# Second attention: ACT takes the row sums of all 512 tiles from its exponentials, DVE folds none

### What is the reference?

```python
xn = _layernorm(x, axis=-1)
x = x + _L1_attn_ref(xn, ...) + _L1_ffn_ref(xn, ...)

def _L1_attn_ref(x, w_in, b_in, w_out, b_out):
    x_proj = (x @ w_in.T + b_in).reshape(b, l, h, -1)
    q, k, v = jnp.split(x_proj, 3, axis=-1)
    att = jnp.einsum('blhd,bmhd->blmh', q, k) * scale
    att = jax.nn.softmax(att, axis=2)
    opt = jnp.einsum('blmh,blhd->blhd', att, v).reshape(b, l, d)
    return opt @ w_out.T + b_out
```

### Which lines change?

ACT gives `accum_out` with every exponential of the second attention and DVE's fold is gone. DVE keeps its wait for the tile's release at each tile. ACT's wait for the folds on every second tile is gone, and from head 8 on it waits at each tile for the weights of the group before last. `dve_weigh` has no wait of its own for the sums.

```diff
-def sum_by_act(n, i):
-    s = n % H * NT + i
-    return n < HEADS - H and 12 <= s < 104 and s % 4 == 1
...
         def act_exp1(act, o, n, i):
             tile = o.filled(act, ("qk1", n, i))
-            if n:
-                if i % 2 == 0:
-                    act.wait_ge(summed, FOLDS[NT * (n - 1) + i + 2])
-            elif i == 0:
+            if n >= 2 * GROUP:
+                act.wait_ge(w_done, n // GROUP - 1)
+            elif n == 0 and i == 0:
                 act.wait_ge(pv_done, CHG * (GROUPS - 1) + CH)
-            if sum_by_act(n, i):
...
-                nc.scalar.activation(EX[i // 2][:, i % 2, :], tile, ACT.Exp, scale=SCALE1
-                                     ).then_inc(o.release(("qk1", n, i)), 1)
-
-        def dve_fold(dve, o, n, i):
-            o.emptied(dve, ("qk1", n, i))
-            if not sum_by_act(n, i):
-                tile = EX[i // 2]
-                nc.vector.scalar_tensor_tensor(
-                    out=tile[:, i % 2, 0:N // 2], in0=tile[:, i % 2, 0:N // 2], scalar=1.0,
-                    in1=tile[:, i % 2, N // 2:N], op0=ALU.mult, op1=ALU.add,
-                    accum_out=den[n // GROUP % 2][:, n % GROUP, i:i + 1]).then_inc(summed, 1)
-
-        def dve_weigh(dve, u, sums_ready, count):
+            nc.scalar.activation(EX[i // 2][:, i % 2, :], tile, ACT.Exp, scale=SCALE1,
+                                 accum_out=den[n // GROUP % 2][:, n % GROUP, i:i + 1]
+                                 ).then_inc(o.release(("qk1", n, i)), 1)
+
+        def dve_weigh(dve, u):
             side, b = u % 2, u // PER_BATCH
-            dve.wait_ge(sums_ready, count)
...
-                        dve_fold(dve, o, n, i)
+                        o.emptied(dve, ("qk1", n, i))
```

More of the change, by code:

```diff
@@ L69 @@
 ROUTED_JOBS = FIRST_JOBS + SHARED // JOBS
-def sum_by_act(n, i):
-    s = n % H * NT + i
-    return n < HEADS - H and 12 <= s < 104 and s % 4 == 1
-FOLDS = [0]
-for tile_number in range(HEADS * NT):
-    FOLDS.append(FOLDS[-1] + (not sum_by_act(tile_number // NT, tile_number % NT)))
 RING = 3
@@ L1125, in act_exp1 @@
             tile = o.filled(act, ("qk1", n, i))
-            if n:
-                if i % 2 == 0:
-                    act.wait_ge(summed, FOLDS[NT * (n - 1) + i + 2])
-            elif i == 0:
+            if n >= 2 * GROUP:
+                act.wait_ge(w_done, n // GROUP - 1)
+            elif n == 0 and i == 0:
                 act.wait_ge(pv_done, CHG * (GROUPS - 1) + CH)
-            if sum_by_act(n, i):
[L1132 to L1135, removed]
-                                     ).then_inc(o.release(("qk1", n, i)), 1)
-            else:
-                nc.scalar.activation(EX[i // 2][:, i % 2, :], tile, ACT.Exp, scale=SCALE1
-                                     ).then_inc(o.release(("qk1", n, i)), 1)
-        def dve_fold(dve, o, n, i):
-            o.emptied(dve, ("qk1", n, i))
-            if not sum_by_act(n, i):
-                tile = EX[i // 2]
-                nc.vector.scalar_tensor_tensor(
-                    out=tile[:, i % 2, 0:N // 2], in0=tile[:, i % 2, 0:N // 2], scalar=1.0,
-                    in1=tile[:, i % 2, N // 2:N], op0=ALU.mult, op1=ALU.add,
-                    accum_out=den[n // GROUP % 2][:, n % GROUP, i:i + 1]).then_inc(summed, 1)
-        def dve_weigh(dve, u, sums_ready, count):
+            nc.scalar.activation(EX[i // 2][:, i % 2, :], tile, ACT.Exp, scale=SCALE1,
+                                 accum_out=den[n // GROUP % 2][:, n % GROUP, i:i + 1]
+                                 ).then_inc(o.release(("qk1", n, i)), 1)
+        def dve_weigh(dve, u):
             side, b = u % 2, u // PER_BATCH
-            dve.wait_ge(sums_ready, count)
             nc.vector.reciprocal(wsum[side][:], den[side][:]).then_inc(inv_done, 1)
@@ L1310, in general1 @@
             if which == "dve":
-                dve_weigh(eng, u, g1_exp, GROUP * NT * (u + 1))
+                dve_weigh(eng, u)
         SUMS_AT, EXPERTS_AT = 8, 8
@@ L2022, in fast @@
                         if i == NT - 1 and n % GROUP == GROUP - 1:
-                            dve_weigh(dve, n // GROUP, summed, FOLDS[NT * (n + 1)])
+                            dve_weigh(dve, n // GROUP)
                 dve_keep_end(dve, o, B - 1)
```

### Where does the old version spend its time?

How to read it: one execution, slowest core, us unless ns; L and a number is a source line. 1 busy time by engine, 2 the same in 40 slices (tenths; PEclk the granted TensorE clock), 3 DMA queues, 4 the chain that set the end, 5 groups by cost and what they waited for, 6 DMA issues and landing times.

```text
span 1606.2 us, 21365 instructions
## 1 busy us (share of the span) xinstructions
PE 1143.2 (71%) x7855; PEld 447.9 (28%) x7882; DVE 1280.6 (80%) x2310; ACT 1450.8 (90%) x783; POOL 422.6 (26%) x273
## 2 busy tenths in 40 slices
PE   4487787753888879778878675776667667676665
PEld 2132223320424424424424311321222123122112
DVE  6887887981898898798798697857887787868776
ACT  3699999971799999999999999999799888979996
POOL 5174351145023023023023210231231212111200
PEclk8598998975999999999999897899999999989998
DMA  3842543211241221121121321151231023020001
GB/s 93 240 127 59 163 130 102 63 29 47 63 151 44 53 60 50 41 61 50 41 61 47 79 64 35 47 120 33 95 72 33 20 104 77 25 98 25 24 25 53
DMA packets 104020, 112.70 MB, mean 70 GB/s; under 512 B 41684, under 2 KB 75988, under 8 KB 103909
## 3 DMA queue, kind: packets, MB, share of 16 engines
q1 hardware_dynamic: 98484, 99.27, 22.6%
q0 software_dynamic: 4464, 11.09, 2.5%
q10 hardware_dynamic: 960, 0.89, 0.2%
HBM read 66.52 MB, written 44.70 MB: 69 GB/s over the span
## 4 chain that ended last, share of the span: by engine, by line
ACT 59%; DVE 18%; PE 11%; issue 8%; another core or an unknown queue 2%; POOL 1%; DMA 1%; SPq 0%; DVEq 0%; ACTq 0%; POOLq 0%
ACT scores L623 21%; ACT scores L612 20%; ACT exp L1138 12%; DVE scores L587 6%; DVE exp L1145 6%; PE pvb L568 3%; ACT exp L1134 2%; PE ring L553 2%; PE ring L1114 1%; PE ring L833 1%; ACT ht L872 1%; ACT L623 1%; ACT L612 1%; PE aux L1023 1%
## 5 line engine op out<-in xcount | busy, mean ns | idle before, releaser
L587 DVE TENSOR_SCALAR scores<-ring 128x1024 f32<-128x1024 f32 x512 | 589.6, 1214 | 66.7 <-PE ring L553 31.9
L612 ACT ACTIVATE scores<-scores 128x8192 f32<-128x8192 f32 x60 | 417.5, 7021 | 51.7 <-DVE scores L587 43.0
L1138 ACT ACTIVATE exp<-ring 128x1024 f32<-128x1024 f32 x443 | 424.3, 1284 | 38.6 <-PE ring L1114 37.4
L623 ACT ACTIVATE scores<-scores 128x8192 f32<-128x8192 f32 x64 | 445.8, 7020 | 0.2
L1145 DVE SCALAR_TENSOR_TENSOR exp<-exp 128x512 f32<-128x512 f32 x443 | 333.8, 775 | 104.3 <-ACT exp L1138 101.2
L1114 PE MATMUL ring<-stk 128*128 128x512 bf16 x997 | 306.8, 391 | 139.1 <-ACT exp L1138 113.5
L568 PE MATMUL pvb<-scores,val 128*9 128x256 f32 x4096 | 334.7, 396 | 96.7 <-issue 54.8
L553 PE MATMUL ring<-stk 64*128 64x512 bf16 x1024 | 211.1, 409 | 87.1 <-DVE scores L587 65.9
L1114 PEld LDWEIGHTS ring<-stk 128*128 128x128 bf16 x1024 | 66.7, 99 | 355.7 <-ACT exp L1138 261.2
L553 PEld LDWEIGHTS ring<-stk 64*128 64x128 bf16 x1024 | 49.9, 93 | 321.5 <-DVE scores L587 227.8
L568 PEld LDWEIGHTS pvb<-scores,val 128*9 128x9 f32 x4096 | 68.4, 89 | 233.1 <-issue 229.4
(11 more groups left out here) (234 smaller groups left out, 1184.4 us busy)
## 6 DMA issues: line engine op xcount, KB each, us to landing
stk<-stack SPq DMA_DIRECT2D x192, 192.0 KB, 2.8
stack<-qp SPq DMA_DIRECT2D x7, 768.0 KB, 4.3
stack<-kp SPq DMA_DIRECT2D x7, 768.0 KB, 6.5
xj<-xg SPq DMA_DIRECT2D x10, 448.0 KB, 4.4
yg<-yj POOLq DMA_DIRECT2D x10, 448.0 KB, 3.6
stack<-qp SPq DMA_DIRECT2D x7, 512.0 KB, 5.1
stack<-kp SPq DMA_DIRECT2D x7, 512.0 KB, 5.5
stk<-sum_rows SPq DMA_DIRECT2D x128, 24.0 KB
```

Source lines behind the costliest of these rows:

```text
L587: nc.vector.tensor_scalar(S[place][:, j * N:(j + 1) * N], tile, 1e-12, None, ALU.max).then_inc(o.release(("qk", group, place, j)), 1)
L612: nc.scalar.activation(S[place][:], S[place][:], ACT.Sqrt).then_inc(root_done, 1)
L623: nc.scalar.activation(S[place][:], S[place][:], ACT.Exp, scale=-1.0).then_inc(exp_done, 1)
L1138: nc.scalar.activation(EX[i // 2][:, i % 2, :], tile, ACT.Exp, scale=SCALE1).then_inc(o.release(("qk1", n, i)), 1)
```

### What were the times without the change?

| | before |
|---|---|
| median of 3 runs | 1606.43 us |
| profiled execution, its own time | 1607.95 us |
| its span in the profile | 1606.2 us |
| ACT busy over the span | 1450.8 us (90%) |
| DVE busy over the span | 1280.6 us (80%) |
| PE busy over the span | 1143.2 us (71%) |
| 1350 to 1400 us: ACT, DVE, PE busy | 49.32, 40.37, 33.76 us |
| 1400 to 1450 us: ACT, DVE, PE busy | 37.81, 36.02, 35.32 us |

### Faster or slower?

Run time went up by 0.97%.

The changed kernel takes 1622.11 us (median of 6 runs, 1621.87 to 1623.67) where the kernel before, run beside it, took 1606.45 us. The ratio is 1.0097, with a 95% interval of 1.0084 to 1.011: slower by about 1%, 15.7 us.

What follows compares the result with a forecast made beforehand. The prediction took ACT's exponentials to set the second attention's pace, with idle time where PE had no scores ready. Its terms, +40 - 38 - 5 - 1, sum to about -4 us, so 1602 us, between 1594 and 1615.

Steps and rivals of the forecast that it cites:

- second term: ACT's idle time before the second attention's exponentials: of 48.6 us some 10 remain, 38 gone, once DVE's folds are removed.
- The accumulator costs 0.09 us a tile, about +40 us: On ACT in the second attention: 443 more tiles pay for accumulating, 0.99 us between starts against 0.903 for plain tiles.
- DVE's folds hold up PE through the shared PSUM buffer: Second attention: a backlog of folds delays DVE's copy, PE stands at the buffer, ACT waits for nearly all of 48.6 us.
- PE's waits shrink to about the copy itself, some 1.3 us: At the shared PSUM buffer, with 443 folds gone from DVE: each wait of PE falls to some 1.3 us.
- Three filled ring buffers cover a wait as short as the copy: PE's ring to ACT: three filled buffers cover waits of some 1.3 us; PE's float32 products leave some 10 us idle.
- right after the tile that precedes it: DVE's order in the second attention: without folds, DVE reaches each copy directly after the preceding tile; no separate size given.
- Small gaps lose 5 us: Small irregular gaps that count as busy time should lose about 5 us.
- the shorter way from the last exponential to the weighing: End of the second attention: two folds stood between last exponential and weighing; without them 1 us less.
- The other side: Stalls are PE's own preparation products, longer than three tiles cover; about half of 48.6 us goes, 1616 us; slower overall: 0.3.

### Why was the prediction wrong?

The prediction was 1602 us, within 1594 to 1615; the kernel took 1622.11. The main cause of the outcome is the accumulator on ACT, which paces this stage: 0.094 us more for each of 443 tiles, 41 us, against only 24.7 us of ACT's idle time that the change gave back (48.6 to 23.9 us). The cause of the miss is in that second term, which the prediction had at 38 us.

- **The accumulator costs 0.09 us a tile, about +40 us: right.** The distance between starts went from 0.903 to 0.997 us, times 443 that is about +41.5 us. Two kernels with almost no stalls, one with ACT's sums and one with DVE's, differ by 38.7 us (1605.14 and 1566.47); the one with ACT's sums has 1.4 us less idle time and an end about 0.7 us shorter, so the cost itself is about 41 us there too.
- **DVE's folds hold up PE through the shared PSUM buffer: right in its mechanism.** With DVE's folds gone and no accumulator either, ACT's idle time fell from 48.6 to 25.9 us and the kernel took 1580.24 us. With the accumulator added and the folds kept it fell to 38.3 us only, and the time was 1636.8 us. With both, as in the change, it is 23.9 us: the two gains of 22.7 and 10.3 us do not add up, and once DVE is free the slower tiles bring only 2.0 us more.
- **PE's waits shrink to about the copy itself, some 1.3 us: right for four of the five largest.** They became 1.4 us each. The fifth, of the K product for the copy of Q, stayed at 2.3 us (2.7 us before).
- **Three filled ring buffers cover a wait as short as the copy, so that some 10 us of idle time are left: this step failed.** 23.9 us remained, so the term was -24.7 us and not -38. The three tiles must cover the wait, the product and the scores behind it together, and by the rows the last two alone use up all but some 0.3 us. Behind each wait of 1.4 us, in which PE's matmuls stood for about 0.9 us, ACT lost about 0.6 us at full clock; behind the longer one, where they stood for 1.84 us, it lost 1.58 us. A short wait was taken as harmless. When DVE's reads were put two tiles earlier in the changed kernel, nearly all of these waits went, the idle time fell to 8.7 us and the time to 1605.14 us.
- **Why the wait remained with DVE idle:** a free engine does not read sooner than its place in the order allows. In the changed kernel DVE had been idle for 5.50 us when it began to copy a Q product that had been complete for 2.5 us, because it first waits for the exponential of the tile at which the copy is placed. The prediction named this ("right after the tile that precedes it") and did not ask whether the tile itself came too late. The waits of the profile before named who waited for whom, and left open whether the late copy came from the backlog or from its place. It was both: the kernel before with its reads two tiles earlier, folds kept, took 1566.47 us with 10.1 us of idle time.
- **Small gaps lose 5 us: too large.** The sum +41.5 - 24.7 - 0.7 (the shorter way from the last exponential to the weighing) + 0.3 (later start) is +16.4 us, and the span grew by 14.8 us (1606.2 to 1621.0), so about 1.6 us are left for them.
- **The other side was named at 1616 us with half of the stalls remaining.** Half did remain, but its reason, that PE's products are too long, was not the whole: with the same products and hardly a wait before them 8.7 us are left. The upper bound of 1615 us stood below this named case and was too low.

The Trainium skill, "Perfetto Trace Analysis", section "Matmuls", advises that independent matmul groups rotate through PSUM banks so that the evacuation of one overlaps the matmuls of the next. The trace agrees: the score tiles rotate through three buffers, while all products of the preparation share one, and at that one PE waited 1.4 us or more for DVE before 15 of its products. A second shared buffer was not tried.

### What carries over to other kernels?

When work moves from an engine with slack to the one that sets the pace, its price is the change in distance between starts times the count, and here it was paid in full; what the relieved engine gives back is only what a wait on the pacing engine's path loses, and must be worked out stall by stall. For each such stall add up the wait, the product and the refill, and compare the sum with the buffered work: where product and refill use up the buffers, as here, nearly the whole wait goes through, however short it is. Before moving work, look at where the relieved engine's reads stand in its order: if it is idle until its place comes, moving the read is worth a trial, and here it gave 41 us in the kernel before, against the 16 us lost by moving the folds.

### What did the runs show of the hardware?

The same stall costs more when TensorE's granted clock is low. From the kernel with all sums on ACT, PE in stretches around the Q projection of batch 1's and batch 2's preparation, and around the end projection of batches 2, 1 and 0 (stretch, us, PE busy and count, granted clock as a share of 2.4 GHz, DMA share, GB/s):

```profile
1139.00:1142.00 3.00, 3.00 (x7) 0.57 0.00 0
...
1277.00:1279.00 2.00, 2.00 (x7) 1.00 0.00 0
...
1480.00:1484.00 4.00, 3.01 (x19) 1.00 0.02 4
1345.00:1347.00 2.00, 1.78 (x7) 0.50 0.25 59
1209.00:1212.00 3.00, 3.00 (x14) 0.65 0.16 44
```

At the Q projection ACT stood for 1.88 us at a mean clock of 0.57 and for 0.58 us at 1.00; at the end projection for 2.22 us at 0.50, for 2.27 us at 0.65 and for 0.61 us at 1.00. In front of all five PE's matmuls had stood for 0.93 or 0.94 us, and the first matmuls of the Q product then took 1.56 us at the lower clock and 1.10 us at the full one:

```profile
1142.21 1.02 ACT L1119 ACTIVATE exp<-ring 128x1024 f32<-128x1024 f32 x1 [1.88 <-PE ring L1103]
...
1211.26 1.02 ACT L1119 ACTIVATE exp<-ring 128x1024 f32<-128x1024 f32 x1 [2.27 <-PE ring L1103]
...
1278.92 1.02 ACT L1119 ACTIVATE exp<-ring 128x1024 f32<-128x1024 f32 x1 [0.58 <-PE ring L1103]
...
1347.67 1.02 ACT L1119 ACTIVATE exp<-ring 128x1024 f32<-128x1024 f32 x1 [2.22 <-PE ring L1103]
...
1483.38 1.02 ACT L1119 ACTIVATE exp<-ring 128x1024 f32<-128x1024 f32 x1 [0.61 <-PE ring L1103]
```

A level of 0.50 is 1.2 GHz. The Trainium skill, "TensorE: Matmul & The Clock Gate", section "What's actually happening", says that this clock is gated by how busy the engine has been; both levels are in these rows, but no run here varied the activity to show what sets them. Against their twins at full clock the three stalls lost 1.3, 1.6 and 1.7 us more, so an estimate of the clock's share in these three is 4.6 us of the 23.9. It is not more than an estimate, because DMA traffic differed at the end projections too (a share of 0.25 and 0.16 against 0.02); at the Q projection it was 0.00 both times.

The accumulator's read, 391 ns in the mean by its row, cost 0.094 us of ACT's pace, because it overlaps the next exponential, which starts 0.09 us after it. That was so for single accumulating tiles among plain ones before the change and for 512 in a row after it.
